# Collecting the sums of crossing segments on VectorE in layer 2 of a graph attention kernel

## The edit

Layer 2 no longer stores its running sums and no longer fetches from them; the buffer R2, its semaphores and the waits on them go. Instead VectorE adds, for each tile, the weighed features times a flag into `cap`, one row per partition; the flag (`firstf`) is 1 for edges of the partition's first segment where that segment continues the one of the partition before, so `cap` ends as the partition's own part of that segment. Layer 1 is as it was.

```diff
-                    def store_q(G_):
-                        sp.wait_ge(acc2_made, G_ + 1)
-                        sp.dma_start(q_rows[:, 2 * G_:2 * G_ + 2, :], acc[:, G_ % 3, :, :]).then_inc(q_out[G_ % 3], 16)
...
-                    for G_ in range(PAIRS + 2):
-                        if G_ >= 2:
-                            store_q(G_ - 2)
-                        if G_ >= PAIRS:
-                            continue
+                    for G_ in range(PAIRS):
                         load_hx(G_)
...
                     for G_ in range(PAIRS):
-                        if G_ == PAIRS - 2:
-                            fetch_sums(R2, q_out, 1)
                         write_x1(G_)
...
+                    dve.memset(cap[:, :], 0.0)
...
-                        if G_ >= 3:
+                        if G_ >= 3 and out_of is not None:
                             dve.wait_ge(out_of[a], 16 * (G_ // 3))
...
+                    def collect(G_, j):
+                        t = 2 * G_ + j
+                        dve.scalar_tensor_tensor(cap[:, :], val[:, G_ % 2, j, :], firstf[:, t:t + 1], cap[:, :], ALU.mult, ALU.add)
...
                         if 1 <= T <= PAIRS:
-                            add_even(T - 1, q_out)
+                            add_even(T - 1, None)
+                            collect(T - 1, 0)
                         if 3 <= T < PAIRS + 3:
                             elu2(T - 3)
                         dve.drain()
                         if 1 <= T <= PAIRS:
+                            dve.wait_ge(odd_made, T)
+                            collect(T - 1, 1)
                             add_odd(T - 1, acc2_made)
...
-                    dve.wait_ge(rgot_in, 32)
-                    dve.tensor_tensor(rfix[:, :], C_ps[:, 0:D], rgot[:, 1, :], ALU.add)
+                    dve.drain()
+                    dve.tensor_tensor(rfix[:, :], C_ps[:, 0:D], cap[:, :], ALU.add)
```

More of the change, by code:

```diff
@@ L70, in build @@
     R1 = dram("R1", [EDGES, D], F32)
-    R2 = dram("R2", [EDGES, D], F32)
     F2 = dram("F2", [EDGES + 1, FROW], F32)
@@ L717, in build @@
             rfix = t_("rfix", [P, D])
-            rgot = t_("rgot", [P, 2, D])
+            rgot = t_("rgot", [P, 1, D])
             hfix = t_("hfix", [P, D])
+            cap = t_("cap", [P, D])
             ofix = t_("ofix", [P, D])
@@ L761, in build @@
             r_out = [sm(f"r_out{s}") for s in range(3)]
-            q_out = [sm(f"q_out{s}") for s in range(3)]
             r2_ready, f2_even, mw1e_in, mw1e_hi, hi_made, lo_made, fix_low = (sm(n) for n in (
@@ L767, in build @@
             r_rows = R1.rearrange("(p t) w -> p t w", t=TILES)
-            q_rows = R2.rearrange("(p t) w -> p t w", t=TILES)
             f2_rows = F2[0:EDGES, :].rearrange("(p t) w -> p t w", t=TILES)
```

## What the kernel has to compute

```python
def gat_conv(h, src, dst, W, al, ar, residual):
    feat = (h @ W).reshape(N, H, D)
    ...
    a = ex / denom[dst]
    msg = feat[src] * a[:, :, None]
    rst = jax.ops.segment_sum(msg, dst, num_segments=N)
    if residual:
        rst = rst + h.reshape(N, H, D)
    return jax.nn.elu(rst).reshape(N, H * D)
...
h = gat_conv(features, src, dst, W1, al1, ar1, residual=False)
h = gat_conv(h, src, dst, W2, al2, ar2, residual=True)
```

## Baseline

| | |
|---|---|
| profiled execution | 3178.37 us, span 3176.6 us |
| first store of R2 (L808), and first addition of the input (L1224), start | 838.8 us |
| last addition of the input (L1224) starts | 1093.3 us |
| last scattered write of the phase (L928) starts | 1114.16 us |
| first work after the barrier (L1668) starts | 1125.32 us |
| 934 to 1020 us: busy VectorE, ScalarE, GpSimd; DMA share | 38.57, 34.05, 70.80 us of 86; 0.70 |
| 1020 to 1093 us: the same | 50.33, 42.00, 57.95 us of 73; 0.90 |

### Profiler output for the unedited kernel

How to read it: one execution, slowest core, us unless ns; L and a number is a source line. 1 busy time by engine, 2 the same in 40 slices (tenths; PEclk the granted TensorE clock), 3 DMA queues, 4 the chain that set the end, 5 groups by cost and what they waited for, 6 DMA issues and landing times. The chain is left out here.

```text
span 3176.6 us, 58698 instructions
## 1 busy us (share of the span) xinstructions
PE 2619.6 (82%) x18015; PEld 2279.1 (72%) x18015; DVE 2458.8 (77%) x6899; ACT 1633.0 (51%) x3553; POOL 1610.1 (51%) x1491
## 2 busy tenths in 40 slices
PE   6888855678200059999999899999999999999999
PEld 2666644643100059999999789999999999999998
DVE  8877769979734546666666588889888898889887
ACT  1766636744334434444444355555555555555554
POOL 3777747357788743333332044444444444444443
PEclk7999978999655579999999999999999999999999
DMA  4877748979257822222222133333323332332332
GB/s 99 248 237 243 243 121 272 334 108 99 59 118 166 168 59 81 81 81 81 81 81 74 68 92 92 95 97 89 97 90 96 93 93 90 95 96 90 96 89 69
DMA packets 313534, 377.98 MB, mean 119 GB/s; under 512 B 104217, under 2 KB 244322, under 8 KB 311846
## 3 DMA queue, kind: packets, MB, share of 16 engines
q1 hardware_dynamic: 233190, 263.67, 26.9%
q0 software_dynamic: 80224, 112.94, 16.7%
HBM read 302.17 MB, written 207.16 MB: 160 GB/s over the span
## 5 line engine op out<-in xcount | busy, mean ns | idle before, releaser
L1839 POOL DMA_INDIRECT u_gb<-GS,u_idx x391 | 392.8, 1005 | 767.6 <-ACT u_gb L1929 614.2
L1976 PE MATMUL u_U_ps<-low,u_hT_hi 128*128 128x512 f32 x1564 | 430.2, 396 | 0.0
L1997 PE MATMUL u_O_ps<-low,u_uT_hi 128*128 128x256 f32 x3128 | 419.8, 277 | 0.0
L1562 POOL DMA_INDIRECT m_xin<-Xfull,m_idx x196 | 202.7, 1034 | 413.1 <-ACT m_xn L1683 352.2
L1949 ACT ACTIVATE u_xn<-u_xt,u_nmr,u_rstd 128x256 f32<-128x256 f32 x391 | 214.6, 596 | 336.2 <-DVE u_nmr L1879 336.2
L1997 PEld LDWEIGHTS u_O_ps<-low,u_uT_hi 128*128 128x128 f32 x3128 | 386.6, 188 | 0.0
L1976 PEld LDWEIGHTS u_U_ps<-low,u_hT_hi 128*128 128x128 f32 x1564 | 293.6, 188 | 72.8
L1897 DVE SCALAR_TENSOR_TENSOR u_uT_lo<-u_uT_ps,u_uT_hi 128x512 fp32r<-128x512 f32 x391 | 252.0, 686 | 81.4 <-ACT u_uT_hi L1955 75.5
L1955 ACT ACTIVATE u_uT_hi<-u_uT_ps 128x512 fp32r<-128x512 f32 x391 | 212.7, 596 | 143.0 <-PE u_uT_ps L1987 141.4
L1929 ACT ACTIVATE u_gb<-ub1r 128x512 f32<-128x512 f32 x391 | 226.5, 627 | 95.0 <-DVE u_ua L1909 84.5
L1976 PE MATMUL u_U_ps<-low,u_hT_lo 128*128 128x512 f32 x782 | 263.5, 418 | 4.2 <-DVE u_hT_lo L1891 4.2
(11 more groups left out here) (366 smaller groups left out, 6902.7 us busy)
## 6 DMA issues: line engine op xcount, KB each, us to landing
u_xt<-Xfull SPq DMA_DIRECT2D x195, 256.0 KB, 2.6
out_dram<-u_ot SPq DMA_DIRECT2D x195, 256.0 KB, 2.8
Xfull<-in_x SPq DMA_DIRECT2D x78, 510.0 KB
R<-b_acc SPq DMA_DIRECT2D x98, 256.0 KB, 2.3
GS<-m_gs SPq DMA_DIRECT2D x49, 512.0 KB, 4.3
F<-b_high SPq DMA_DIRECT2D x49, 260.0 KB, 5.1
b_fring<-by_dst SPq DMA_DIRECT2D x49, 256.0 KB
H<-b_h SPq DMA_DIRECT2D x49, 256.0 KB
```

The lines of the kernel that those rows point to most:

```text
L1562: pool.indirect_dma_start(out=xin[:, s, j, q, :], out_offset=None, in_=Xfull, in_offset=bass.IndirectOffsetOnAxis(ap=idx[:, s, j, q:q + 1] ...
L1839: pool.indirect_dma_start(out=gb[:, s, j, :], out_offset=None, in_=GS, in_offset=bass.IndirectOffsetOnAxis(ap=idx[:, s, j:j + 1], axis=0), ...
L1976: mm = pe.matmul(U_ps[j][:, :], hT[h_part][:, k, j * P:(j + 1) * P], uw1[w_part][:, k, :], start=((w_part, h_part) == PARTS[0] and k == 0) ...
L1997: mm = pe.matmul(O_ps[:, j * D:(j + 1) * D], uT[u_part][:, j, m, :], uw2[w_part][:, m, :], start=((w_part, u_part) == PARTS[0] and m == 0) ...
```

## Expected

GpSimd's scattered writes were taken to set the pace in nearly all of layer 2's loop, VectorE in ten tight pairs. The sum, 8 - 1.4 + 1 = +7.5 us, gave 3188.5 us, range 3183.5 to 3193.5.

## Timing with the edit

The kernel needs nearly the same time, 0.24% more.

The changed kernel took 3189.76 us in the median of 16 runs (3187.47 to 3192.58), beside 3181.71 us for the kernel before (3179.46 to 3184.61): ratio 1.0024, 95% interval 1.0018 to 1.0031, that is 8.05 us slower.

The account below looks back on a forecast made before the run.

Parts of the forecast that it names:

- Ten tight pairs at 0.8 us each, about 8 us, not won back afterwards: Layer 2's loop, where VectorE also splits weights: two added operations lengthen ten pairs without slack by 0.8 us each, about 8 us.
- Where VectorE waits for writes to land, the collecting is hidden: Rest of layer 2's loop: the 0.8 us added per pair fits into VectorE's slack, 1.03 us in one step, costing nothing.
- A busier VectorE holds up GpSimd's issues by another microsecond: Layer 2's scattered writes: one begun inside a VectorE operation took 1.93 us instead of 1.55; may add another microsecond.
- The fetch gone, 1.4 us off the end: GpSimd's list in layer 2: one fetch goes, 1.07 us and 0.31 us before it, 1.4 us off the end.
- The stores lie on a queue for which nothing on this path waits, so they weigh nothing: Layer 2's loop: 49 stores of 256 KB leave SyncE's queue, which nothing on this path waits for; no term in the sum.
- The strongest other side: without the stores' traffic, writes land sooner and the loss shrinks to the saved fetch: Layer 2's loop: scattered writes land and issue sooner, GpSimd's backlog shrinks; 3181 us, or 3178 at best; no separate chance given.

## Looking back

### Why the prediction was right, and where a term was off

The changed kernel is slower because its two extra VectorE operations a pair lengthen the twelve steps in which VectorE also splits the MLP weights; in each of them it waits 1.91 us for ScalarE, and in ten it has no slack (the tight steps): such a step takes 6.09 us instead of 5.30, first to last chunk 68.1 us instead of 60.6, and GpSimd, whose scattered writes set the end of the phase, waits 16.2 us for VectorE instead of 6.4. With the collecting left out the kernel took 3182.05 us (ratio to the kernel before 1.0008, 0.9999 to 1.0017); with the wait for ScalarE taken out of the steps instead, all sums collected, it took 3174.00 us, and the kernel before with that same edit took 3173.37: given slack in those steps, the change costs nothing that could be measured.

- *Ten tight pairs at 0.8 us each, about 8 us, not won back afterwards.* Right: a step grew by 0.79 us and this stage by 7.6 us, and GpSimd's waits for VectorE, 16.2 us, are 15.1 with collecting only in the twelve steps and 8.6 with collecting only outside them. Behind them VectorE needs 3.5 us a pair (3.6 forecast), and from the last chunk to the last write only 0.8 us came back, less than the fetch.
- *Where VectorE waits for writes to land, the collecting is hidden.* Right for it alone: with 74 of 98 operations, all outside the twelve steps, the kernel took 3180.14 us, ratio 0.9999. Perhaps not wholly right beside the others: with only the 24 in the twelve steps it took 3184.14 us (ratio 1.0015, 1.0006 to 1.0025), where the full change has 1.0024 (1.0018 to 1.0031). The intervals overlap, so that the other 74 add to the loss is not shown by the times; in the traces they do by 3.2 us, 2.8 of it ahead of the first write.
- *A busier VectorE holds up GpSimd's issues by another microsecond.* Not where the forecast put it, on the scattered writes: the 98 writes took 166.3 us in sum before and 164.1 after. It was GpSimd's stores of sorted rows, of which the sum says nothing, that got longer: ahead of the first write they took 62.3 us in sum instead of 59.3, and that stretch grew by 3.0 us, and by nearly as much in each kernel that collects there (79.6 to 80.1 us against 76.6 to 77.2 without). The next stretch, with shorter writes, gave 1.8 us back.
- *The fetch gone, 1.4 us off the end.* The last stretch shrank by 0.8 us, and the times show no gain: without collecting the kernel took 3182.05 us beside 3180.01 before, an interval from no difference to 0.17% slower. Open at that size.
- *The stores lie on a queue for which nothing on this path waits, so they weigh nothing.* This step failed, as far as five runs tell. With stores, fetch and collecting together the kernel took 3195.21 us, ratio 1.0046 (1.0032 to 1.0060). So the collecting, with the stores still there, costs about 15 us, and taking stores and fetch away then wins about half of it back: the difference of the two ratios, 0.22%, is some 7 us (2 to 12 by the two intervals), of which the fetch explains 1.4. No wait in layer 2's loop ends with one of these stores; but with them the scattered writes land 0.4 us later (4.4 us in the median against 4.0), their issues take 166.8 us in sum against 164.1, and GpSimd stands idle for 2.6 us more. Without collecting, the writes' issues take 1.5 us more with the stores than without (166.3 against 164.8), and the times show no gain from leaving the stores out. How the stores do this was not tried apart.
- *The strongest other side: without the stores' traffic, writes land sooner and the loss shrinks to the saved fetch.* The first half happened, 4.0 us to landing instead of 4.6; the loss did not shrink to the saved fetch with it, since VectorE doesn't wait for writes in the tight steps. If the 15 us above hold, it did shrink, from there to 8.

So the sum, 7.5 us, met 8.05 with its main term measured as sized and its small terms off in both directions: 3.0 us more ahead of the first write, where the sum has nothing, and 1.8 back behind it, where the sum has a microsecond of loss. That these nearly cancel is luck.

### What to carry to other kernels

Price an operation on an engine with slack by the stage where it has none: the VectorE here waited 97 us for transfers in this loop and yet most of the loss was made in twelve steps. Before trading DMA traffic for compute, look for a wait inside those steps that can move instead: letting VectorE take its half of the weights a step behind ScalarE's won 6 us in the kernel before, more than the fetch that the change saves, and some 13 us in the changed kernel (the ratio fell from 1.0024 to 0.9983), more than the change cost. And an effect measured alone need not add up: leaving out the stores won nothing that could be measured without the collecting, and with it, as far as five runs tell, several microseconds.

### What the runs showed that was not expected

GpSimd's issue of an indirect transfer (a transfer by a list of row numbers) is stretched when it begins inside one of several VectorE operations of the loop, and the two engines then fall in step. At the start of the loop, where neither engine waits for the other, the kernel before stores a sorted row (L898, after the change L888) every 1.34 us, two for each of VectorE's 2.70 us steps; the changed kernel one every 1.74 us, two for each step of 3.48 us. Timeline before, then after:

```profile
847.64 0.69 DVE L1230 SCALAR_TENSOR_TENSOR b_h<-b_ex,b_fring 128x512 f32<-128x512 f32 x1
848.14 1.03 POOL L898 DMA_INDIRECT by_src<-f_pay,b_place  x1 [0.30 <-issue]
...
849.48 1.06 POOL L898 DMA_INDIRECT by_src<-f_pay,b_place  x1 [0.30 <-issue]
...
850.84 1.03 POOL L898 DMA_INDIRECT by_src<-f_pay,b_place  x1 [0.30 <-issue]
```
```profile
849.65 0.69 DVE L1223 SCALAR_TENSOR_TENSOR b_h<-b_ex,b_fring 128x512 f32<-128x512 f32 x1
849.76 1.42 POOL L888 DMA_INDIRECT by_src<-f_pay,b_place  x1 [0.31 <-issue]
...
851.40 0.69 DVE L1217 TENSOR_TENSOR b_fring<-b_fring,b_acc 128x512 f32<-128x512 f32 x1
851.48 1.45 POOL L888 DMA_INDIRECT by_src<-f_pay,b_place  x1 [0.30 <-issue]
...
853.24 1.42 POOL L888 DMA_INDIRECT by_src<-f_pay,b_place  x1 [0.30 <-issue]
...
864.97 0.97 POOL L888 DMA_INDIRECT by_src<-f_pay,b_place  x1 [0.30 <-issue]
```

With VectorE idle a store's issue takes 0.97 us (last row); begun 0.1 us into a VectorE operation of 0.69 us it takes 1.42 to 1.45, and begun half a microsecond into one (848.14) 1.03. In these rows what counts is how much of the running operation is left, and later operations in the same issue add nothing visible. That is no rule for every issue: in the changed kernel a row begun at 840.05 us, inside a VectorE reciprocal (one input) with 1.36 us left, took 0.97 us; one begun at 996.72 us, 0.02 us behind the start of a two-input operation, 0.99; and four scattered writes, begun 0.15 to 0.18 us before the end of a collecting operation with the ELU starting 0.1 us or less behind their own start, took 2.17 to 2.21 us, where a write takes 1.55 undisturbed. The Trainium skill, "SBUF — State Buffer", section "Who interferes with whom", says that a VectorE instruction with two inputs in SBUF contends with a GpSimd instruction that reads SBUF. The operations shown here have two such inputs, and the lengthened issues (1.42 to 1.45 us against 0.97) agree with it; what in the issue waits, such as the reading of the row numbers, was not tried apart.
